# A third home for one-hot batches and another place for ACT's weight squares, in a fused graph layer on one core

**Profiler page.** One profiled execution on the slowest core, in us unless ns is written; L12 is line 12 of the kernel. 1 busy time (PEld: TensorE's weight loads), 2 busy tenths in 40 slices (PEclk: granted clock), 3 DMA queues, 4 the chain that ended last, 5 costly groups with the idle time before them and its releaser, 6 DMA issues.

```text
span 1458.2 us, 20220 instructions
## 1 busy us (share of the span) xinstructions
PE 1283.3 (88%) x7100; PEld 866.5 (59%) x7100; DVE 821.0 (56%) x1478; ACT 524.8 (36%) x984; POOL 530.6 (36%) x542
## 2 busy tenths in 40 slices
PE   1996776897679999999999999999999999778985
PEld 1763453654446666666665666666666555457775
DVE  6566677868745545454553222222222998878675
ACT  3323626458532222222221232222221212248952
POOL 1003777777767777776000000000004840223000
PEclk9988888998879999999999999999999999989998
DMA  9860000000323232222210422212222444110002
GB/s 270 285 228 1 1 1 1 1 1 1 90 69 82 52 76 50 75 61 65 72 43 24 121 65 65 64 46 62 64 64 66 131 126 129 44 44 1 1 1 88
DMA packets 46192, 99.52 MB, mean 68 GB/s; under 512 B 19079, under 2 KB 31252, under 8 KB 46002
## 3 DMA queue, kind: packets, MB, share of 16 engines
q1 hardware_dynamic: 32814, 98.55, 23.8%
q0 software_dynamic: 13312, 0.13, 0.7%
HBM read 75.79 MB, written 22.85 MB: 68 GB/s over the span
## 4 chain that ended last, share of the span: by engine, by line
PE 66%; DVE 20%; ACT 5%; issue 5%; DMA 1%; POOL 1%; SPq 0%; DVEq 0%; ACTq 0%; POOLq 0%
PE psum L1705 63%; DVE scr L1216 4%; DVE scr L948 3%; PE psum L2066 1%; DVE scr L1174 1%; ACT scr L1367 1%; POOL acc L571 1%; DVE scr L1167 1%; DVE big L1151 1%; DVE scr L1178 1%; DMA rows<-in_x 1%; DVE scr L1164 1%; DVE scr L1161 1%; DVE acc L1233 1%; PE psum L2044 1%
## 5 line engine op out<-in xcount | busy, mean ns | idle before, releaser
L550 POOL DMA_INDIRECT counts<-big,eidx x416 | 422.7, 1016 | 252.7 <-issue 130.9
L1705 PE MATMUL psum<-rows,scr 125*125 125x512 f16 x1250 | 278.3, 381 | 11.5 <-DVE scr L1164 9.3
L1705 PE MATMUL psum<-big,scr 125*125 125x512 f16 x1250 | 278.5, 379 | 1.0 <-DVE big L1068 1.0
L1705 PEld LDWEIGHTS psum<-rows,scr 125*125 125x125 f16 x1250 | 170.4, 137 | 113.3 <-DVE scr L1164 10.0
L1705 PEld LDWEIGHTS psum<-big,scr 125*125 125x125 f16 x1250 | 169.9, 137 | 95.2 <-DVE big L1068 1.5
L566 POOL MEMSET big<- 128x4 f16 x1 | 0.1, 115 | 422.1 <-PE psum L1705 422.1
L1705 PE MATMUL psum<-wb,scr 128*125 128x512 f16 x600 | 137.5, 379 | 1.4 <-DVE scr L1051 1.4
L1032 DVE TENSOR_SCALAR scr<-psum,col 125x256 f32<-125x256 f32 x25 | 12.1, 485 | 172.1 <-PE psum L1705 172.1
L1705 PEld LDWEIGHTS psum<-wb,scr 128*125 128x125 f16 x600 | 81.1, 136 | 45.8 <-DVE scr L1051 1.9
L1705 PE MATMUL psum<-big,wm 128*128 128x313 f32 x312 | 95.0, 455 | 12.3 <-ACT big L1420 7.2
L1705 PE MATMUL psum<-wb,big 128*125 128x256 f16 x600 | 75.7, 280 | 23.8 <-DVE big L1227 21.1
(11 more groups left out here) (367 smaller groups left out, 1909.1 us busy)
## 6 DMA issues: line engine op xcount, KB each, us to landing
scr<-counts SPq DMA_DIRECT2D x75, 683.6 KB
counts<-wb SPq DMA_DIRECT2D x25, 683.6 KB
counts<-big,eidx POOLq DMA_INDIRECT x416
scr<-counts SPq DMA_DIRECT2D x75, 79.3 KB
scr<-in_x SPq DMA_DIRECT2D x25, 125.0 KB
rows<-in_x SPq DMA_DIRECT2D x5, 560.0 KB
out<-acc SPq DMA_DIRECT2D x5, 560.0 KB
wb<-in_w SPq DMA_DIRECT2D x1, 2048.0 KB, 10.6
```

The source lines that it names most:

```text
L550: pool.indirect_dma_start(cells, bass.IndirectOffsetOnAxis(ap=eidx[:, r * EQ + g:r * EQ + g + 1], axis=0), evalue[:, at_c:at_c + 1], None, ...
L1705: return pe.matmul(o, l, r, start=start, stop=stop)
```

**Timings so far.**

| | us |
|---|---|
| median of 3 runs | 1459.4 (1458.06 to 1460.7) |
| the profiled execution, its own time | 1460.05 |
| its span in the profile | 1458.2 |
| PE busy, of the span | 1283.3 (88%) |
| DVE busy, of the span | 821.0 (56%) |
| ACT busy, of the span | 524.8 (36%) |

**Computes.**

```python
x_n = layernorm(x)                               # x: 3125 nodes x 256
# graph part, three layers (256->1024, 1024->512, 512->256), 53125 edges sorted by dst
deg  = segment_sum(1, dst) + 1                   # how many edges end in a node
dinv = deg ** -0.5
agg  = segment_sum(h[src] * dinv[src] * dinv[dst], dst) + h * dinv**2
x_l  = layer_norm(relu(agg + b))
# mixing part, one position, so a chain of products per node
h = relu(batchnorm(W_qkv z)); s = W_pw (w_dw h)  # then q, k, v; q * sum(k v) / sum(v)
x = x + graph(x_n) + mix(x_n)
x = x + routed_ffn(layernorm(x))                 # the half of the rows with the largest weight
```

**Change tried.** One-hot batches 0 to 20 take turns among three homes, the third in the first five tiles of `acc`, and batches 21 to 31 between the first two; a batch waits for the last degree that read its home. ACT's 28 squares, which stood in groups of seven after its second and third product square (`out_square`) of chunks 0 and 1, stand in front of the first one and right after it: 8 and 4 in chunk 0, 10 and 6 in chunk 1.

```diff
@@ -238,8 +238,8 @@
     TW = 32
     OW = DB * (P + TW)
     onehot = []
-    for s in range(2):
-        o = G * D + s * OW // 2
+    for s in range(3):
+        o = G * D + s * OW // 2 if s < 2 else 0
         oh = acc[:ER, o:o + OW // 2].bitcast(BF16)
         onehot.append((oh[:, 0:DB * P].rearrange("p (j q e) -> p j q e", j=DB // 2, e=2),
                        oh[:, DB * P:OW].rearrange("p (j t e) -> p j t e", j=DB // 2, e=2)))
@@ -360,6 +360,9 @@

         return bank(j if j < 4 else 5, P, D)

+    HOME = [b % 3 if b < 21 else (b - 21) % 2 for b in range(sum(DEGREE_RUNS))]
+    HOME_FREE = [max([p + 1 for p in range(b) if HOME[p] == HOME[b]], default=0) for b in range(len(HOME))]
+
     HALF_BATCHES = (((11, 12), (12, 12), (12, 14), (14, 17), (17, 20), (20, 22)),
                     ((22, 23), (23, 23), (23, 25), (25, 28), (28, 30), (30, 32)))
     PIECES_AT = {(2, 4): (0, 2), (2, 5): (2, 4), (3, 3): (4, 6), (3, 4): (6, 8), (3, 5): (8, 10), (4, 0): (10, 12)}
@@ -712,9 +715,9 @@
                                  op1=ALU.mult).then_inc(milestone("zscale_ready"), 1)

         def half_batch(b):
-            ohp, oht = onehot[b % 2]
-            if b >= 2:
-                dve.wait_ge(sem("degree_used"), b - 1)
+            ohp, oht = onehot[HOME[b]]
+            if HOME_FREE[b]:
+                dve.wait_ge(sem("degree_used"), HOME_FREE[b])
             done.did(dve.tensor_tensor(ohp, free(edp16, b * DB, [[2, DB // 2], [0, P], [1, 2]]),
                                        free(iop, 0, [[0, DB // 2], [2, P], [1, 2]]), ALU.is_equal))
             dve.tensor_tensor(oht, free(edt16, b * DB, [[2, DB // 2], [0, TW], [1, 2]]),
@@ -1464,10 +1467,6 @@

         def besides(c, at):

-            if c < 2 and at < 3:
-                lo, hi = SQUARES_AT[c][at]
-                if hi > lo:
-                    weight_squares(lo, hi)
             if c == 2 and at == 0:
                 scale_roots()
             if (c, at) in PREPARED_AT:
@@ -1478,7 +1477,7 @@
                 if rhi > rlo:
                     rows_high(rlo, rhi)

-        SQUARES_AT = (((0, 0), (0, 7), (7, 14)), ((14, 14), (14, 21), (21, 28)))
+        SQUARES_AT = (((0, 8), (8, 12)), ((12, 22), (22, 28)))
         PREPARED_AT = {(2, 1): (0, 0, 2, 0, 3), (2, 2): (0, 2, 4, 3, 6), (3, 0): (2, 4, 6, 6, 9),
                        (3, 1): (4, 6, 8, 9, 12), (3, 2): (6, 8, 10, 12, 15), (3, 3): (8, 10, 12, 0, 0),
                        (4, 0): (10, 12, 12, 15, 18), (4, 1): (12, 12, 12, 18, 21), (4, 2): (12, 12, 12, 21, 24)}
@@ -1489,10 +1488,14 @@
             act.copy(umax_row[c % 2], umax[0:1, :])
             if c >= 1:
                 out_keep(c - 1)
+            if c < 2:
+                weight_squares(*SQUARES_AT[c][0])
             out_square(c, 0)
             if c >= 1:
                 out_root(c - 1)
             besides(c, 0)
+            if c < 2:
+                weight_squares(*SQUARES_AT[c][1])
             if c < NC - 1:
                 for m in range(3):
                     hidden(c + 1, m)
```

**Estimate beforehand.** The prediction took the VectorE, TensorE and ACT chain to set the pace until the chunks end; 17.9 + 1.4 + 4.7 - 0.6 = 23.4 us saved gave 1436 us, range 1431 to 1444.

**After the run.** Run time went down by 1.8%.

The changed kernel took 1434.54 us (median of 6 runs, 1432.88 to 1438.78), the kernel before 1460.22 us (6 runs). The ratio is 0.9823, 95% interval 0.9809 to 0.9837: 25.7 us faster. The profiled execution took 1434.22 us, its span is 1432.4 us.

A forecast was written before the change was run, and what follows sets the result against it.

The forecast's parts named there:

- The waits of 7.08 and 10.85 us: Chunk 0, VectorE's one-hot batches 16 and 19 waiting for a home: a third home removes both waits, saving 17.9 us.
- The spread moves up and does not become the new end: Chunk 0: the spread starts earlier too, with VectorE's second quotient earlier and seven 5.5 us squares gone from ahead of it.
- A head start of 1.4 us before chunk 0: Before chunk 0: batch 8, which waited 6.25 us, runs early, so one batch less precedes TensorE's degree 9; saves 1.4 us.
- 4.7 us in chunk 1: Chunk 1: without squares ahead, ACT starts on the spread some 4.8 us earlier, 2.6 of it the hidden-tile gap; saves 4.7.
- the overrun of 0.6 us: Head of chunk 1: ten squares, 7.3 us, exceed ACT's idle 6.75 us and delay the mixed rows, costing up to 0.6 us.
- Nothing behind takes it back: After the changed chunks: no gain is lost, as TensorE bounds the aggregation and its scatters are some 30 us ahead.
- The strongest way to the other side: Both chunks: the spread sets the pace, waits only change name, squares overrun both heads; 1463 us, chance of slower 0.02.

**Why the prediction was right.**

**What set the time.** The forecast was 1436 us within 1431 to 1444, by way of two waits of VectorE in chunk 0 that fall away; measured were 1434.54 us against 1460.22. The main cause of the gain is that VectorE no longer waits for TensorE to free a home of a one-hot batch at batches 16 and 19. With these two waits put back into the changed kernel it took 1450.94 us beside 1459.84 us of the kernel before, so that 25.7 us of gain shrink to 8.9 (to 9.9 by the ratio). The rest is the squares' new places: alone they gave 1453.61 us beside 1461.56, 8.0 us. The forecast of 23.4 us of gain came this near in part by luck: a head start that was counted and hardly came, time that was lost in chunks 2 and 3, and time that was won at the end of the kernel nearly cancel.

**The waits of 7.08 and 10.85 us go, 17.9 us.** Right, and slightly small. Chunk 0 lost 19.4 us. The sum left out a third wait of the same kind, 0.65 us at batch 13, and what TensorE's clock gives back. Before, TensorE stood idle 7.47 us at the end of chunk 0, the granted clock fell to 0.50 (1.2 GHz), and its next four matmuls took 2.46 us:

```profile
196.28 2.46 PE L1705 MATMUL psum<-acc,scr 128*128 128x313 f32 x4 [7.47 <-ACT acc L1441]
```

In the changed kernel they took 1.32 us, as the granted clock was 1.00 (2.4 GHz) all through the last 30 us of the chunk. VectorE, which had waited 0.56 us for their result at the end of the chunk, no longer did. The page *TensorE: Matmul & The Clock Gate* of the Trainium skill says in its section "What's actually happening" that throttled is the default state and activity lifts it. The rows agree: the clock fell in that idle time and rose again once TensorE worked; its mean over chunk 0 was 0.76 before and is 0.86 now.

**The spread moves up and does not become the new end.** Right. VectorE was busy for 46.06 of the chunk's 46.75 us, so nothing else bounds it. With the squares back at their old places the spread did become the end, and chunk 0 took 50.47 us.

**A head start of 1.4 us before chunk 0.** Right in its mechanism, wrong as a gain. From the first one-hot batch to the start of the first spread product the kernel before took 53.32 us (64.10 to 117.42), the changed one 51.83 (63.27 to 115.10): 1.5 us. Then the product in front of chunk 0, whose result VectorE needs to start the chunk, ran at the low level of the clock (granted 0.50 instead of 1.00), and 1.1 us were gone again. Its rows, in the changed kernel and in the one before:

```profile
128.88 2.42 PE L1708 MATMUL psum<-acc,scr 128*128 128x313 f32 x4 [0.47 <-DVE col L864]
```

```profile
131.19 1.29 PE L1705 MATMUL psum<-acc,scr 128*128 128x313 f32 x4 [0.47 <-DVE col L861]
```

This was no accident of one execution: from the first batch to the start of chunk 0 all four profiles with a third home and the squares moved, and the one with the third home alone, took 68.15 to 68.26 us, the two of the kernel before 68.45 and 68.49. So 0.3 us of the 1.4 remained.

**4.7 us in chunk 1, less 0.6 us for squares that overrun its head.** Together 4.1 us were forecast and 5.2 us measured. As the forecast meant it, it was right: with the squares moved alone, where TensorE came into the chunk at its low clock as before, chunk 1 took 58.37 us instead of 62.26, 3.9 us less. The gap in the hidden tiles gave 3.0 us of it at batch 27 (a wait of 5.62 us instead of 8.64) where 2.6 were expected, and batch 30 waited 1.0 us less, where the other 2.1 us were expected to come from the spread. The step that failed is the overrun of 0.6 us: in the changed kernel it was 0.07 us (VectorE's product ended at 187.98, ACT squared it at 188.05). ACT was free for the ten squares 2.4 us after the chunk's start, where in the kernel before it would have been after 3.4 us, because TensorE, at its full clock there, handed it the sums before them sooner. With the squares moved alone the overrun was 0.9 us. The full clock at the head of chunk 1 is a gain that the forecast did not have, and it takes both halves of the change: VectorE was through with the mixed rows 14.1 us after the chunk's start instead of 15.0, with the third home alone too, but there it then waited 10.13 us at batch 27.

**"Nothing behind takes it back."** This step missed, without harm to the sum. Chunks 2 and 3 took 2.5 us more and the last chunk with the first two aggregations 0.8 us more, all with the same instructions; then the last stretch gave 3.4 us, which the forecast did not have either. In chunk 2 TensorE did 24 matmuls in 7.11 us where the kernel before took 5.42, and, soon behind an idle time of 4.5 us, eight in 3.85 us instead of 2.66, at a granted clock of 0.91 over the chunk instead of 0.97. That the clock was lower is shown; why chunk 2 took 59.2 to 59.5 us in all six profiles of a changed placement, and 56.4 and 58.3 in the two of the kernel before, stays open.

**The strongest way to the other side** was that the spread paces both chunks and the waits only change their name. The third home alone, 17.5 us faster, rules it out.

**What to carry to other kernels.**

When an engine waits for a buffer, look at which reader frees it and what stands in front of that reader in its own order: the 10.85 us here were spent on spread products of the next chunk, which stood in front of that reader, and one more buffer moved the question to a reader that had long run. Side jobs belong into waits that the chain of results makes, not between two links of that chain; here 28 squares stood behind the second and third product and cost 8 us, while there was free time in front of the first. Ask of a wait that lets TensorE idle what stands behind it: put back, a wait of 6.6 us cost some 9, as the chain went on through TensorE's next products at half the clock, while one of 6.1 us cost 6.2 in its chunk, as VectorE had other work until these products were done.

**What the runs showed of the hardware that had not been expected.**

A clash of VectorE and GpSimd near the end depends on which starts first. In the second profile of the kernel before, GpSimd's operation began 0.15 us ahead of VectorE's, and VectorE's took 3.50 us instead of 0.87:

```profile
1302.85 3.44 POOL L590 TENSOR_SCALAR scr<-big 125x1280 f32<-125x1280 f32 x1 [30.52 <-PE psum L2142]
...
1303.00 3.50 DVE L1227 SCALAR_TENSOR_TENSOR big<-big,col 128x626 f16<-128x626 f32 x1
```

In the changed kernel VectorE began 0.36 us ahead and took its usual time, and GpSimd's took 3.81 us instead of 3.44:

```profile
1280.76 0.87 DVE L1230 SCALAR_TENSOR_TENSOR big<-big,col 128x626 f16<-128x626 f32 x1
...
1281.12 3.81 POOL L593 TENSOR_SCALAR scr<-big 125x1280 f32<-125x1280 f32 x1 [30.78 <-PE psum L2145]
```

The Trainium skill, page *SBUF — State Buffer*, section "SBUF: two separate sides", calls the port pair that these two engines share an exclusive lock: where VectorE's instruction has two inputs in SBUF and GpSimd's reads SBUF, as here, whichever starts first has it for the whole instruction, and the other fully blocks. The trace agrees in that here the one that comes second loses, and not both. That VectorE was blocked up to GpSimd's end it does not bear out: its operation ended 0.21 us behind GpSimd's (1306.50 and 1306.29), and alone it takes 0.87 us. GpSimd's times are rough, though.

Of eight profiles GpSimd was ahead here in three, by 0.15 to 0.18 us: the two of the kernel before and the one with batch 19's wait put back. VectorE was ahead in the other five, by 0.2 to 0.6 us. From VectorE's first count of this stretch (L1216 before, L1219 in the changed kernel) to the first of the final rows the three took 148.4 to 148.5 us and the five 145.5. So some 3 us of the 3.4 that the last stretch gave, and of the 25.7 measured, go with an order of some tenths of a microsecond at an end that the change does not touch. This holds for the profiled executions; whether the others fell the same way was not measured, and no run changed this order alone.
